# A one-layer macaron transformer on eight cores: whole products in the first gated layer with later loads, and the last head group scored in two parts

## Chip, cores and metric

The kernel runs on one Trainium2 chip, one program on all 8 cores. Each core computes one of the eight sequences, with no traffic between cores. The metric is the device time of the slowest core, in microseconds (us); less is better.

## What is computed

For each core, x is [512, 128] float32. The reference, cut to what matters:

```python
x = x + 0.5 * ffn(layernorm(x))
x = x + attn(layernorm(x))
x = x + 0.5 * ffn(layernorm(x))      # the same weights as the first one

def ffn(x):        # ternary weights, hidden width 512, a scale for each output row
    h = silu(tlin(x, w1)) * tlin(x, w2)          # the gated layer
    h = gelu(tlin(h, h1)); h = gelu(tlin(h, h2)) # two hidden layers, 512 x 512
    return tlin(h, w3)

def attn(x):       # 16 heads of 8, rotary positions, causal softmax
    h = rms_norm(x, norm1_w)
    y = x + softmax(q k / sqrt(8), causal) v @ wo.T
    h2 = rms_norm(y, norm2_w)
    return y + (silu(h2 @ iw1.T) * (h2 @ iw3.T)) @ iw2.T   # inner gated layer
```

## The kernel before

There is no scheduler: each engine's program is written out by hand, and engines wait for each other on semaphores. So the order of the calls in each engine's block is the order of work on that engine. x stands as four tiles of 128 rows; all layers are done in two halves j (256 rows each), and the hidden width in four chunks c of 128. PSUM has 8 banks; a `Ring` fixes for each use which bank it takes and which engine's read gives it free.

**First feed-forward network.** A float32 product is split: activations and weights have a part HI that the fp32r format holds and a rest LO. Since ternary weights have no rest, one fp32r product with HI and one with LO of the activation are enough; the kernel checks that. `dve_low_halves` (L642) takes the maximum of the low 16 bits of each weight tensor, `pe_flag` (L664) sums these over the partitions with a tiny matmul, `dve_flag` writes a flag, and `pe_flag_value` loads it into a TensorE register. The products then stand in an If (inexact, plain float32 products) and an Else (fp32r products), so TensorE branches: in `pe_gated_by_flag` (L279 to L289) once for each chunk, in `pe_hidden` (L361 to L374) too. The gated layer of the first network: x is loaded, VectorE makes mean and variance (L150 to L158), GpSimd the factor (L178), VectorE the normalised tile xn (L187), TensorE transposes it (L245), ScalarE writes HI (L252), VectorE LO (L259), then for each (j, c) two products a and u, Silu on ScalarE (L296), the product with u on VectorE (L318), HI on ScalarE (L302), LO on GpSimd or VectorE (L341). Slots of g and hf are four deep. Then h1 and h2 (16 chunks, each 8 matmuls) and the output `pe_out` (L408).

The weights w1 and w2 go to fp32r by two ScalarE casts (L630), h1 by one GpSimd (L627) and one ScalarE cast, h2 by VectorE. Loads: w1 and the scales from ScalarE's queue, all else from SyncE's, one after the other; each quarter of h1 and h2 waits for an earlier load to land, the loads after them (w3, s3, norms, wa, tables, iw, iw2) for nothing.

**Attention.** Heads go in four groups c of four. For a group: the row maxima (L806 to L823), the scores of ten units u of 512 columns (`pe_scores`, L846), an exp for each unit on ScalarE (`act_exp`, L857), four masks on GpSimd (`pool_mask`, L868), the context product (`pe_context`, L880), its copy (L897), its transposes (L909) and the division (L926, L928). A unit is four times a head's key tile 0 with all 512 queries, four times key tiles 1 and 3 of a head, two times key tile 2 of two heads. The context of group c-1 is made inside group c, after unit 5. The last group's context is made after all its units, front queries (0 to 255) and back queries (256 to 511) in two banks; each half then goes copy (L903), transposes (L917), division, transposes (L942), copy (L947, L951), output product wo (L958), residual (L964). The second norm takes ScalarE's squares (L164), GpSimd's factor, VectorE's xn (L190), transposes and split; then the inner gated layer (L271) and its output, and the second feed-forward network, which follows the first one with all weights in place. `KEEP_CLOCK` counts matmuls with zeros (L688) that keep TensorE busy.

## Time and profile before

| | us |
|---|---|
| three runs: median (lowest to highest) | 152.51 (151.99 to 153.73) |
| the profiled execution | 152.17 |
| its span on the slowest core, core 2 | 150.5 |
| spans of the eight cores | 148.2 to 150.5 |
| busy on core 2: TensorE, ScalarE, VectorE, GpSimd | 129.0, 91.7, 81.8, 35.3 |

The span runs from a core's first instruction to its last; 152.17 - 150.5 = 1.67 us lie around it. "Busy" counts time in which an instruction of that engine is under way. The chain of waits goes back from the last instruction to what released each step; "issue" in it is time in which an engine waited for nothing that the profile shows.

### The profile page before, as it was taken

How to read it: one execution, taken by the hardware profiler on the slowest of the kernel's cores; microseconds unless marked ns; L12 is line 12 of the kernel's file. 1: busy time of each engine (PE TensorE's matmuls, PEld its weight loads, DVE VectorE, ACT ScalarE, POOL GpSimd, SP SyncE). 2: the span in 40 equal slices, each digit the busy share in tenths (PEclk: the TensorE clock that was granted, in tenths of full speed). 3: DMA queues.
4: the chain of work that ended last, by engine and by line, in shares of the span. 5: the costliest groups of instructions: out<-in, count | busy, mean ns of one | idle time of the engine just before them, and what ended most of it. 6: DMA issues, size and time to landing. Idle time of an engine off the chain costs nothing.

```text
span 150.5 us, 3272 instructions; the slowest of 8 cores (148.2 to 150.5 us)
## 1 busy us (share of the span) xinstructions
PE 129.0 (86%) x926; PEld 97.3 (65%) x926; DVE 81.8 (54%) x206; ACT 91.7 (61%) x199; POOL 35.3 (23%) x65
## 2 busy tenths in 40 slices
PE   4784955999987799999999999887799967899993
PEld 1253855999943557567548555444399755899992
DVE  1687646640466759989957931023464767453011
ACT  3328794764255599768848849684353248997520
POOL 5322550000246550002413304140400113300000
PEclk9999699999999999999999999999999999999999
DMA  3685945000000000000000000000000000000002
GB/s 111 205 173 159 162 140 207 4 4 0 0 4 0 2 0 0 7 0 0 2 4 0 0 0 4 0 0 0 0 7 0 0 4 2 4 4 4 4 0 70
DMA packets 2613, 4.85 MB, mean 32 GB/s; under 512 B 672, under 2 KB 1056, under 8 KB 2592
## 3 DMA queue, kind: packets, MB, share of 16 engines
q1 hardware_dynamic: 2304, 4.30, 11.0%
q10 hardware_dynamic: 288, 0.27, 0.6%
q8 instruction: 14, 0.23, 0.6%
q14 instruction: 7, 0.06, 0.1%
HBM read 4.30 MB, written 0.26 MB: 30 GB/s over the span
## 4 chain that ended last, share of the span: by engine, by line
PE 67%; issue 8%; ACT 8%; DMA 8%; DVE 6%; POOL 0%; DVEq 0%; SPq 0%; ACTq 0%; POOLq 0%
PE psum L374 21%; PE psum L846 9%; PE psum L408 7%; PE psum L880 6%; PE psum L806 5%; ACT wide L791 5%; DMA raw_h<-in_ffn_h 4%; PE psum L271 4%; DMA raw_w<-in_ffn_w 3%; PE psum L288 3%; PE psum L779 2%; PE psum L289 2%; PE psum L808 2%; PE psum L729 1%; PE psum L909 1%
## 5 line engine op out<-in xcount | busy, mean ns | idle before, releaser
L374 PE MATMUL psum<-wide,h 128*128 128x256 f32 x256 | 32.1, 286 | 3.6 <-issue 3.6
L374 PEld LDWEIGHTS psum<-wide,h 128*128 128x128 f32 x256 | 31.4, 194 | 4.1 <-issue 4.0
L815 DVE TENSOR_REDUCE neg_max<-psum 128x1 f32<-128x384 f32 (+3 forms) x44 | 25.7, 636 | 4.4 <-PE psum L808 3.9
L857 ACT ACTIVATE place<-psum 128x512 f32<-128x512 f32 x40 | 22.3, 617 | 9.3 <-PE psum L846 8.8
L806 PE MATMUL psum<-wide,qT 128*128 128x512 f32 (+1 forms) x44 | 18.0, 426 | 0.6 <-ACT qT L785 0.4
L868 POOL TENSOR_SCALAR_AFFINE_SELECT place<-place 128x512 f32<-128x512 f32 x16 | 10.0, 635 | 35.1 <-ACT place L857 35.1
L846 PE MATMUL psum<-qT,wide 128*128 128x384 f32 (+2 forms) x64 | 17.9, 356 | 0.3
L688 PE MATMUL psum<-zero 128*128 128x512 bf16 x50 | 14.8, 422 | 2.0 <-DVE ones L1107 2.0
L178 POOL TENSOR_TENSOR ln_factor<-ln_base,exponent 128x2 f32<-128x2 f32 x8 | 5.6, 703 | 34.6 <-DVE ln_base L158 34.3
L398 ACT ACTIVATE hy<-psum,scales 128x256 f32<-128x256 f32 x16 | 7.6, 475 | 8.8 <-PE psum L374 8.6
L288 PE MATMUL psum<-xT,w 128*128 128x256 f32 x32 | 10.0, 336 | 3.3 <-DVE xT L259 1.9
L846 PEld LDWEIGHTS psum<-qT,wide 128*128 128x128 f32 x64 | 10.3, 192 | 3.1 <-issue 2.8
L416 DVE TENSOR_TENSOR x<-x,psum 128x256 f32<-128x256 f32 x6 | 2.5, 422 | 17.3 <-PE psum L408 17.3
L808 PE MATMUL psum<-mask,ident 128*128 128x128 bf16 (+2 forms) x44 | 11.2, 254 | 0.0
L391 DVE TENSOR_TENSOR wide<-g,wide 128x256 fp32r<-128x256 f32 x16 | 6.8, 424 | 6.6 <-ACT g L385 6.6
L288 PEld LDWEIGHTS psum<-xT,w 128*128 128x128 f32 x32 | 6.6, 208 | 5.5 <-issue 5.3
L341 POOL TENSOR_TENSOR wide<-hf,wide 128x256 fp32r<-128x256 f32 x10 | 7.2, 730 | 12.5 <-ACT wide L302 12.5
L806 PEld LDWEIGHTS psum<-wide,qT 128*128 128x128 f32 x44 | 8.3, 189 | 2.6 <-issue 2.3
L688 PEld LDWEIGHTS psum<-zero 128*128 128x128 bf16 x50 | 5.3, 107 | 7.1 <-issue 4.8
L296 ACT ACTIVATE g<-psum,scales 128x256 f32<-128x256 f32 x16 | 7.3, 466 | 3.8 <-PE psum L289 3.5
L880 PE MATMUL psum<-place,V 128*16 128x256 f32 (+3 forms) x144 | 9.6, 404 | 0.0
L318 DVE SCALAR_TENSOR_TENSOR hf<-psum,scales,g 128x256 f32<-128x256 f32 x16 | 7.6, 483 | 3.7 <-ACT g L296 2.8
(106 smaller groups left out, 211.1 us busy)
## 6 DMA issues: line engine op xcount, KB each, us to landing
raw_h<-in_ffn_h SPq DMA_DIRECT2D x4, 512.0 KB, 5.6
place<-in_attn_w SPq DMA_DIRECT2D x2, 256.0 KB, 7.4
raw_w<-in_ffn_w ACTq DMA_DIRECT2D x1, 256.0 KB, 3.8
x<-in_x SPq DMA_DIRECT2D x1, 256.0 KB, 3.4
raw_w<-in_ffn_w SPq DMA_DIRECT2D x1, 256.0 KB, 5.1
w<-in_ffn_w SPq DMA_DIRECT2D x1, 256.0 KB, 8.3
wa<-in_attn_qkvo SPq DMA_DIRECT2D x1, 256.0 KB, 9.4
iw<-in_attn_w SPq DMA_DIRECT2D x1, 256.0 KB, 6.9
```

The lines of the kernel that those rows point to most:

```text
L288: pe.matmul(bank, w[:, cols], self.b.xT[:, j, HI], start=True, stop=False)
L318: self.nc.vector.scalar_tensor_tensor(self.b.hf[:, self.slot(key)], self.ring.bank(("a", "u", j, c), SH), scale[:, c:c + 1], self.b.g[:, s ...
L374: last = pe.matmul(bank, w[:, k, cols], self.b.H[:, j, src, k, dp], start=(k == 0 and dp == HI), stop=(k == KC - 1 and dp == LO))
L408: last = pe.matmul(bank[:, i * P:(i + 1) * P], self.b.hy[:, j, k, i * P:(i + 1) * P], w[:, k, :], start=(k == 0 and i == 0), stop=(k == KC ...
L688: pe.matmul(psum[:, bank, :], zeros.to_broadcast([P, P]), zeros.to_broadcast([P, S]), start=True, stop=True)
L806: pe.matmul(heads, qT[:, c, i * P:(i + 1) * P], kz[:, HG * c + r0:HG * c + r0 + n, 0:width], start=True, stop=False)
L808: pe.matmul(heads[:, :, i * P:width], ident16[:, :], mask16[:, :].unsqueeze(1).to_broadcast([P, n, P]), start=False, stop=True).then_inc(X ...
L815: v.tensor_reduce(neg_max[:, c % 2, i, r0:r0 + n], seen, AX_X, ALU.max, negate=True).then_inc(X.read["dve"], 1)
L846: last = pe.matmul(bank[:, col:col + S - j * P if j != 3 else S], kz[:, HG * c + r, j * P:(j + 1) * P], qT[:, c, j * P:S], start=True, sto ...
L857: act.activation(PT[:, c % 2, u], psum[:, score_bank(n), :], ACT.Exp, scale=SCALE).then_inc(exps, 1)
L868: g.affine_select(out=view, in_=view, compare_op=ALU.is_ge, fill=0.0, base=0, pattern=[[0, HG], [1, P]], channel_multiplier=-1).then_inc(m ...
L880: last = pe.matmul(psum[SLOT * r:SLOT * r + NV, bank, first:past], V[:, j, HG * c + r, :], PT[:, c % 2, u, at + first:at + past], start=(j ...
```

## The change

In the first feed-forward network's gated layer the products are whole: float32 weights times float32 activations, without If and without split, check or cast of w1 and w2 before them. What they need for the second network (check, flag, fp32r copies) is done on VectorE after h1 and on TensorE beside h2. The transposed activations go whole, half 0 by ScalarE, half 1 by VectorE, and half 1 is transposed after chunk 0. GpSimd casts all of h1. The loads of w3 and later wait for h1, then for the first output. In attention the last head group has units of its own: first the front queries of all heads (units 0 to 2), then the back ones; the context of group 2 comes after unit 3, the front context of the last group after unit 5, its transposes after unit 7. Output, residual and squares of the front half come before the back half's. The second half of the inner layer is transposed after three chunks in place of two. Fewer zero matmuls are issued.

```diff
+    def pe_gated_whole(self, pe, j, weights, chunks=range(KC)):
+        self.ring.wait_read(pe, ("xT", "a", j))
+        for c in chunks:
+            for kind, w in zip("au", weights):
+                bank = self.ring.pe_take(pe, ("a", kind, j, c), SH)
+                pe.matmul(bank, w[:, c * P:(c + 1) * P], self.b.xTw[:, j], start=True,
+                          stop=True).then_inc(self.ring.filled, 1)
...
+def split_units():
+    units = [[(r, 0, 0, SH, 0), (r + 1, 0, 0, SH, SH)] for r in range(0, HG, 2)]
+    units += [[(r, 1, P, SH, P * r) for r in range(HG)]]
+    for key in range(NT - 1):
+        units += [[(r, key, SH, S, 0), (r + 1, key, SH, S, SH)] for r in range(0, HG, 2)]
+    return units + [[(r, 3, 3 * P, S, P * r) for r in range(HG)]]
...
+    split = [(0, 0, 2, 0, SH, 2), (1, 2, 1, 0, P, 3), (2, 7, 2, 0, SH, 9), (3, 9, 1, 0, P, 10)]
...
+XT_AFTER = 1
 Y_AFTER = 2
-IY_AFTER = 2
+IX_AFTER, IY_AFTER = 3, 1
+LAST_CONTEXT_AT, LAST_READ_AT, FRONT_AT, FRONT_READ_AT = 3, 4, 5, 6
...
@@ sync
-                sp.dma_start(raw["w2"], ffn_w12[1]).then_inc(loaded["w2"], 16)
-                for (name, (t, k)), landed in zip(pieces.items(), ("w1", "w2", "h1a", "h1b")):
+                sp.dma_start(raw_w1[:, :], ffn_w12[0]).then_inc(loaded["w1"], 16)
+                sp.dma_start(raw_w2[:, :], ffn_w12[1]).then_inc(loaded["w2"], 16)
+                for (name, (t, k)), landed in zip(pieces.items(), ("x", "w1", "h1a", "h1b")):
...
+                A.wait_filled(sp, ("h1", 0, 2))
                 sp.dma_start(w3[:, :, :].rearrange("p k o -> p (k o)"), ffn_w3).then_inc(loaded["w3"], 16)
...
+                A.wait_filled(sp, ("h1", 1, 0))
                 sp.dma_start(wa[:, :], attn_qkvo).then_inc(loaded["wa"], 16)
...
+                A.wait_filled(sp, ("h1", 1, 3))
                 for n in range(2):
                     sp.dma_start(raw[f"iw{n}"], attn_w13[n]).then_inc(loaded["iw"], 16)
+                A.wait_filled(sp, ("y", 0))
@@ scalar
-                act.dma_start(raw["w1"], ffn_w12[0]).then_inc(loaded["w1"], 16)
-                act_weights(act, "w1")
-                act_weights(act, "w2")
-                f1.act_xT(act, "a", 0, None)
-                f1.act_xT(act, "a", 1, None)
+                f1.act_xT_whole(act, 0)
-                f1.act_gated(act, 0, scales[:, 0], {2: lambda: act_weights(act, "h1b")})
+                f1.act_gated(act, 0, scales[:, 0])
...
+                        if c == NG - 1 and u == LAST_READ_AT:
+                            act_context(act, c - 1)
+                        if c == NG - 1 and u == FRONT_READ_AT:
+                            act_last_context(act, 0)
@@ vector
+                for j in range(HALVES):
+                    ln[0].dve_normalise(dve, j, fb.xn[:, j], xh[j], True).then_inc(f1.xn_ready.sem, 1)
+                dve.wait_ge(loaded["scales"], 16)
                 dve_low_halves(dve, "h1a")
...
+                dve_scaled_w3(dve)
+                for name in ("w1", "w2"):
+                    dve_low_halves(dve, name)
+                for name in ("w1", "w2", "iw0", "iw1"):
+                    dve_weights(dve, name)
+                dve_flag(dve, "w")
...
                 dve_last_ctxT(dve, 0)
+                dve_cT(dve, 0)
+                dve_attn(dve, 0)
                 dve_last_ctxT(dve, 1)
-                dve_attn(dve, 0)
                 dve_cT(dve, 1)
+                ln[2].dve_normalise(dve, 0, fb.xn[:, 0], y2h[0], False).then_inc(f2.xn_ready.sem, 1)
                 dve_attn(dve, 1)
@@ tensor
-                pe_flag(pe, "w")
-                f1.pe_xT(pe, "a", 1, ident[:, :])
-                pe_keep_clock(pe, "flag w")
-                inexact_w = pe_flag_value(pe, "w")
+                f1.pe_gated_whole(pe, 0, W12, range(XT_AFTER))
+                f1.pe_xT(pe, "a", 1, ident[:, :])
+                f1.pe_gated_whole(pe, 0, W12, range(XT_AFTER, KC))
+                f1.pe_gated_whole(pe, 1, W12, [0])
                 pe_flag(pe, "h1")
+                f1.pe_gated_whole(pe, 1, W12, [1, 2])
                 inexact_h1 = pe_flag_value(pe, "h1")
+                f1.pe_gated_whole(pe, 1, W12, [3])
...
+                        if c == NG - 1 and u == LAST_CONTEXT_AT:
+                            pe_group_context(pe, c - 1)
+                        if c == NG - 1 and u == FRONT_AT:
+                            pe_front_context(pe)
+                            pe_ctxT(pe, c - 1)
+                        if c == NG - 1 and u == FRONT_READ_AT + 1:
+                            pe_last_ctxT(pe, 0)
...
+                pe.wait_ge(exps, NU * c + 7)
+                pe_context(pe, c, range(NTH), LAST_CTX_BANK[1], (SH, S), 3)
                 pe_cT(pe, 0)
+                masks.wait(pe, (c, 2))
+                pe_context(pe, c, [2], LAST_CTX_BANK[1], (SH, S), 3)
+                pe_wo(pe, 0)
+                masks.wait(pe, (c, 3))
+                pe_context(pe, c, [3], LAST_CTX_BANK[1], (SH, S), 3).then_inc(ctx_done, 1)
                 pe_last_ctxT(pe, 1)
                 pe_cT(pe, 1)
                 pe_wo(pe, 1)
```

## Rows read from the trace of the kernel before

**Rows 1.** Cores: span, mean granted TensorE clock.

```profile
core 2: 150.5 us, clock 0.989
core 3: 149.9 us, clock 0.989
```

**Rows 2.** Timelines, cores 2 and 3: start, duration, engine, line; TensorE enters h1's second half.

```profile
26.54 9.86 PE L374 MATMUL psum<-wide,h 128*128 128x256 f32 x80
...
25.95 1.22 PE L374 MATMUL psum<-wide,h 128*128 128x256 f32 x8 [0.47 <-issue]
```

**Rows 3.** Chain of waits, core 2, in order of time: start, duration, what.

```profile
6.67 6.39 DMA raw_h<-in_ffn_h
...
21.03 3.24 issue
...
26.61 9.79 PE psum L374 x80
36.40 1.79 PE psum L408 x16
```

**Rows 4.** Timeline, core 2, up to the first gated product.

```profile
4.56 0.49 DVE L150 BATCH_NORM_STATS2 ln_stats<-x 128x6 f32<-128x128 f32 x2 [2.75 <-DMA x<-in_x]
...
6.63 0.69 DVE L642 TENSOR_REDUCE inexact<-raw_w 128x1 f32<-128x512 uint16 x1
...
7.23 0.59 DVE L187 TENSOR_SCALAR xn<-x,ln_mv,ln_factor 128x128 f32<-128x128 f32 x2
...
7.97 0.41 PE L245 MATMUL psum<-ident,xn 128*128 128x128 f32 x2 [1.46 <-DVE xn L187]
...
8.48 0.38 ACT L252 ACTIVATE xT<-psum 128x256 fp32r<-128x256 f32 x1 [1.15 <-PE psum L245]
...
8.74 0.24 PE L664 MATMUL psum<-inexact,ones 128*1 128x1 f32 x4
...
10.43 0.39 PE L288 MATMUL psum<-xT,w 128*128 128x256 f32 x1
```

**Rows 5.** Timeline, core 3: x lands; h1 begins.

```profile
5.96 0.49 DVE L150 BATCH_NORM_STATS2 ln_stats<-x 128x6 f32<-128x128 f32 x2 [4.16 <-DMA x<-in_x]
...
20.51 4.10 PE L374 MATMUL psum<-wide,h 128*128 128x256 f32 x32 [0.39 <-issue]
```

**Rows 6.** Stretches, core 2: engines' busy time (count), granted clock, DMA share, GB/s.

```profile
10.40:18.70 8.30, 6.04 (x37) 5.35 (x38) 6.10 (x12) 6.41 (x15) 2.98 (x5) 0.83 0.88 170
15.70:18.70 3.00, 2.84 (x15) 2.58 (x14) 1.69 (x5) 2.47 (x7) 1.25 (x3) 0.53 1.08 151
```

**Rows 7.** DMA queues, core 2: packets, MB, share; from 14 to 21, then 21 to 25.

```profile
q1 hardware_dynamic: 376, 0.80, 74.1%
...
q8 instruction: 2, 0.03, 3.5%
```

**Rows 8.** Timeline, core 2, from the third group's end to the inner layer.

```profile
91.17 4.06 ACT L857 ACTIVATE place<-psum 128x512 f32<-128x512 f32 x8
...
92.43 0.63 POOL L868 TENSOR_SCALAR_AFFINE_SELECT place<-place 128x512 f32<-128x512 f32 x1 [0.74 <-ACT place L857]
...
93.83 2.35 PE L880 MATMUL psum<-place,V 128*16 128x512 f32 x32
...
98.14 1.11 ACT L857 ACTIVATE place<-psum 128x512 f32<-128x512 f32 x2
...
103.20 0.68 PE L958 MATMUL psum<-wa,cT 128*128 128x128 f32 x4
...
105.21 0.68 PE L958 MATMUL psum<-wa,cT 128*128 128x128 f32 x4 [0.68 <-DVE cT L951]
...
106.49 0.48 DVE L190 TENSOR_SCALAR xn<-y,ln_factor 128x128 f32<-128x128 f32 x2
...
108.95 1.67 PE L271 MATMUL psum<-xT,iw 128*128 128x256 f32 x12 [0.55 <-DVE xT L261]
...
112.22 1.49 PEld L271 LDWEIGHTS psum<-xT,iw 128*128 128x128 f32 x12 [0.15 <-issue]
```

More of the change, by code:

```diff
@@ L618, in build @@
         max_hi, max_ready = sem("max_hi"), sem("max_ready")
-        scores, exps, masks = sem("scores"), sem("exps"), sem("masks")
+        scores, exps = sem("scores"), sem("exps")
+        masks = Events(sem("masks"), [step[0:2] for step in mask_steps()])
         ctx_done, ctx_read = sem("ctx_done"), sem("ctx_read")
@@ L871, in build, with pool_mask @@
-        MASKED_BY = {0: 1, 1: 2, 3: 3, 2: 4}
-        def pe_context(pe, c, j, bank=CTX_BANK, first=0, past=S):
-            first = max(first, j * P)
-            pe.wait_ge(masks, HG * c + MASKED_BY[j])
-            for r in range(HG):
-                u, col = next((u, at) for u, unit in enumerate(UNITS) for head, key, at in unit if (head, key) == (r, j))
-                at = col - j * P
-                last = pe.matmul(psum[SLOT * r:SLOT * r + NV, bank, first:past], V[:, j, HG * c + r, :],
-                                 PT[:, c % 2, u, at + first:at + past], start=(j == KEY_ORDER[0]),
-                                 stop=(j == (KEY_ORDER[-1] if past == S else NTH - 1)))
+        def pool_mask(pool, group):
+            for c, key, first, units, at, step, past in mask_steps():
+                if c == group:
+                    pool.wait_ge(exps, NU * c + past)
+                    view = PT[:, c % 2, first:first + units].rearrange("p u s -> p (u s)").rearrange(
+                        "p (n q) -> p n q", q=step)[:, :, at:at + P]
+                    g.affine_select(out=view, in_=view, compare_op=ALU.is_ge, fill=0.0, base=0,
+                                    pattern=[[0, HG], [1, P]], channel_multiplier=-1).then_inc(masks.sem, 1)
@@ new lines, in pe_context @@
+        def pe_context(pe, c, keys, bank=CTX_BANK, cols=(0, S), last_key=KEY_ORDER[-1]):
+            for key in keys:
+                pieces = [(u, piece) for u, unit in enumerate(UNITS[c]) for piece in unit
+                          if piece[1] == key and cols[0] <= piece[2] < cols[1]]
+                for n, (u, (r, _, first, past, at)) in enumerate(pieces):
+                    last = pe.matmul(psum[SLOT * r:SLOT * r + NV, bank, first:past], V[:, key, HG * c + r, :],
+                                     PT[:, c % 2, u, at:at + past - first], start=(key == 0 and n < HG),
+                                     stop=(key == last_key and n >= len(pieces) - HG))
@@ L888, in pe_group_context, with pe_front_context @@
                 pe.wait_ge(ctx_read, c)
-            for key in KEY_ORDER:
-                last = pe_context(pe, c, key)
-            last.then_inc(ctx_done, 1)
+            masks.wait(pe, (c, KEY_ORDER[-1]))
+            pe_context(pe, c, KEY_ORDER).then_inc(ctx_done, 1)
+        def pe_front_context(pe):
+            pe.wait_ge(v_zeroed, 1)
+            masks.wait(pe, (NG - 1, 1))
+            pe_context(pe, NG - 1, range(NTH), LAST_CTX_BANK[0], (0, SH), 1).then_inc(ctx_done, 1)
         def act_context(act, c):
```

180 lines of the change are left out of this document (81 added, 99 removed).

## The prediction

> **What bounds the kernel now.** I read the cores first: core 2 is the slowest with 150.5 us, at a granted clock of 0.989, and core 3 has 149.9 [rows 1]. Then I looked in the timelines for a point after which both cores do the same. It is TensorE's entry into the second half of h1: core 2 is there at 26.54, core 3 at 25.95 [rows 2], so 150.5 - 26.54 = 123.96 and 149.9 - 25.95 = 123.95 us are left. What the first quarter loses or gains on a core comes out whole at its end.
>
> In that quarter the chain of waits of core 2 has two large pieces that are no work: 6.39 us for a load of h1, and 3.24 us of "issue" ahead of h1's second pair of chunks [rows 3]. The timeline shows why the gated layer starts late: x is there at 4.56, but VectorE checks w1 (0.69) before it normalises, and the first product starts at 10.43, 5.87 us after x [rows 4]. On core 3 x is there at 5.96, 1.4 us later, and h1 begins at 20.51, but without the 3.24 us [rows 5]. From x to h1's second half core 2 takes 26.54 - 4.56 = 22.0 us, core 3 20.0.
>
> In the gated layer (10.40 to 18.70) no engine is full: TensorE 6.04, VectorE 6.10, ScalarE 6.41 of 8.30 us. They wait for each other, and from 15.7 TensorE runs at 0.53 of its clock, that is mostly at 1.2 GHz [rows 6]. The DMA engines are 0.88 busy.
>
> The 3.24 us: from 14 to 21 us the queues show data packets alone (74.1% of all engines), the queue of instructions has its two packets between 21 and 25 [rows 7]. TensorE has then just come to a branch of h1, and goes on at 24.27, after them. So I read it as code that came late, behind data. The Trainium skill, page "Runtime: NRT & Kernel Launch", section "Instruction fetch mechanics", says that a taken branch whose target is outside the window of two fetched blocks stalls until it is fetched; by that rule, the trace agrees.
>
> In attention's last group ScalarE's exps set the pace: eight in 4.06 us, about 0.48 each, then the rest ends at 98.14 + 1.11 = 99.25; after it the output products start at 103.20 and 105.21, and the inner layer at 108.95 [rows 8].
>
> **The front, part by part.** I count from x (t, the start of L150).
>
> Start of the products. The check of w1 goes from ahead of xn, which can start at 6.63 instead of 7.23, so transposes and ScalarE's copy come 0.60 earlier: the copy ends at 8.48 + 0.38 - 0.60 = 8.26 [rows 4]. VectorE's LO part, the flag and the second transposes no longer stand ahead of the first product; with 0.15 of latency it starts at 8.4, t + 3.85 instead of t + 5.87.
>
> Length. A plain float32 product is two passes, and its cost is not in this layer's rows. The nearest row: 16 passes of 128 columns in 1.79 us, 0.112 each [rows 3]; with 256 columns twice as much, 0.224, so 0.45 a product. From below, if a fixed part is in it, it can't be less than what the two fp32r products take now, 2 x 0.1224 (80 in 9.79 us, rows 3). I take 0.45: 16 products 7.2 us, against 3.9 for the 32 now. With half 1's transposes 0.41, the flag of h1 0.24 and its load, taken as long again, h1 starts at t + 3.85 + 7.2 + 0.9 = t + 11.95. TensorE now sets the pace: ScalarE loses three casts and VectorE two checks and two LO parts, and both fit into 8.3 us today. Were that cover gone (the checks of h1 waiting for its load), the start would go with the load.
>
> Then 32 matmuls of 0.1224 are 3.92 us, and 0.24 for a flag: h1's second half at t + 16.1.
>
> x itself. w1 leaves ScalarE's queue and stands behind x on SyncE's, so x no longer shares the engines with it. Bounds: 0 and 1.4 us (the two cores' difference); I take 0.7 on core 3 and 0.35 on core 2, as core 2's x has less to gain. Core 3: 5.26 + 16.1 = 21.4; core 2: 4.2 + 16.1 = 20.3. The slowest goes from 26.54 to 21.4, 5.1 us less. In core 3's terms: 2.0 by the earlier start, 0.7 by x, the rest by TensorE no longer waiting or running slow from 15.7 on.
>
> Code. About 8 If bodies are gone, so the edge of a fetched block, now behind h1's second chunk, lies further on, some four chunks by my count of the instructions, in the second half. The block before it is entered early in h1, when the loads of h1 and h2 are nearly done, and w3 and all behind it wait for h1's third chunk. I take no stall; bounds 0 and 3.24 us.
>
> Later loads. On SyncE's queue w3, s3 and norms now stand behind h1's third chunk, wa and tables behind its fifth, iw behind its eighth, iw2 behind the first output. Their readers stand behind all of h1, most behind both outputs; the tight one is iw. It feeds casts that only the inner layer needs, but on VectorE the first output's residual is queued behind them, and TensorE is there after 48 matmuls of h2 (5.9 us) and an output of 1.79, 7.7 us after iw is issued; a load took 6.39 us in the crowd [rows 3]. I cost these at nothing; without that cover it is 1 to 2 us.
>
> Flag of w. Its matmuls go beside h2, 0.24 us on TensorE's path [rows 4]; its load comes where TensorE waits for VectorE's norm, so nothing. Front: -5.1 + 0.2 = -4.9 us.
>
> **The last group, part by part.** In the present times. The context of group 2 goes from behind unit 5 to behind unit 3. It starts now at 93.83; group 2's last mask ends at 92.43 + 0.63 = 93.06 [rows 8], so it can start at 93.15 and take the same 2.3 us, to 95.45: 0.7 sooner. But in the row of eight exps two are group 2's, so only units 0 to 3 run before it, not 0 to 5; unit 4's exp starts at about 95.95. After it come six exps (2.9 us), two copies out of PSUM of about an exp's length (0.9) and two waits, as TensorE is in order: group 2's transposes stand ahead of unit 6, the front's ahead of unit 8, and both wait for a copy (1.1 together, an estimate of one step each). The exps end at 100.9, 1.6 later than 99.25. Two masks of 0.63 follow one another, to 101.9.
>
> A step from engine to engine takes 0.61 here: four of them (xn, transposes, copy, LO) lie between 106.49 and 108.95 [rows 8]. Front half: its division is done before the exps end; TensorE then has the back's first products, to about 101.0, and after the transposes and the copy of the front its wo starts at 102.0, 1.2 sooner than 103.20. Back half: its last product waits for the mask (101.9) and for wo (0.68), to 102.9; copy, transposes, division, transposes, copy are five steps, so its wo starts at 106.0, 0.8 later than 105.21. xn of half 0 now stands ahead of the back's residual, right behind that copy, at 105.9 against 106.49, and the inner layer starts 0.6 sooner, at 108.35. Half 1, however, is transposed behind three chunks, not two: 18 matmuls of 0.1224 end at 110.55, and transposes, copy and LO are three steps, so its products start at 112.4, against 112.22 now. From there TensorE does the same work in another order. So I take 0. Bounds: -0.7 (what the context gains goes through) and +1.6 (the exps' delay goes through).
>
> **Sum.** -4.9 + 0 on the profiled execution: span 145.6, with 1.67 around it 147.3; the median of the runs is 0.3 above the profiled one, so **147.6 us**.
>
> **Rivals.** (a) The code stall stays. The Trainium skill, page "DMA: Bandwidth & Descriptors", section "Queues, rings and completion order", says that an engine takes turns between the queues that have work, packet by packet. By that rule, later loads could not hurry a fetch. Rows 7 speak against it. As a mechanism here: the branch that leaves the fetched block still stops for the 3.24 us of core 2, on the slowest core: 150.8. Chance 0.10.
> (b) The last group costs what the exps lose, +1.6: 149.2. For it: the exps are ScalarE's pace; against: the front's lead takes part of it. 0.20.
> (c) The last group gains the 0.7: 146.9, or 146 with x's whole 1.4. 0.15.
> (d) TensorE falls to 1.2 GHz in the whole products, as it did at 15.7 [rows 6]: a stretch of 3.4 us then does half its work, 1.7 lost; 149.3, with two 151. Against it: TensorE is now nearly full in this layer, before it had pauses there. 0.10.
> (e) Slower than before: the code waits until all data traffic is quiet. In rows 7 it came only when the data were nearly through. With loads now strung out behind h1, the last of them, iw, is issued at about 25 (21.4 and half of h1) and lands up to 6.39 us later, at 31, while the branch stands at about 24, so it stops for 7 us. It decides from 5 us on. 147.6 + 7 = 154.6. Chance 0.05.
> The forecast itself: 0.40.
>
> Range: 145.9 (c with x's bound) to 150.4 (b with x at 0, or one slow stretch on top), 8 in 10. About 1% (1.5 us) is what a measurement of this kernel tells from no change, so faster means under 151.0: forecast, b, c, most of a and d give 0.87; within 1% 0.08 (part of a, d); slower 0.05 (e).
>
> **What would show it.** First whole product at x + 3.9 us; two passes of 0.22; h1 at x + 12 and its second half at 20 to 22 us on all cores; no "issue" over 1 us in h1; the last exp's end 1.6 us later counted from the third group's last context; wo's first start 1.2 earlier and second 0.8 later; 124 us from h1's second half to the end. Wrong would be: products that wait for h1's load, a stall at a branch further on, or an inner layer that starts half 1 later than now.

## The result, and the profile after

The changed kernel takes 150.24 us (median of 10 runs, 149.75 to 150.91) against 153.33 for the kernel before in the same rounds; the ratio is 0.982, 95% interval 0.978 to 0.986. It is faster by 1.8%, inside the range; the forecast, 147.6, would have been 3.7% here (against 153.33). Ratios leave out executions in which the cores of one die ran long at a lower clock, so they differ a little from the quotient of two medians. The profiled execution shows a span of 148.9 us where 145.6 was forecast and 150.5 stood before [rows 1].

The cores of the changed kernel (span, granted TensorE clock):

```profile
core 0: 147.9 us, clock 1.000
core 3: 148.9 us, clock 0.987
core 5: 146.5 us, clock 1.000
```

Before, both cores shown had a clock of 0.989 and differed by 0.6 us [rows 1]. Now most run at the full clock, and core 5 is 2.4 us ahead of core 3. So the next views are those of core 3, which ended last, and of core 5. First the timeline of core 3's front (start, duration, engine, line, what it computes; in brackets the idle time before it and what ended it):

```profile
4.21 0.49 DVE L149 BATCH_NORM_STATS2 ln_stats<-x 128x6 f32<-128x128 f32 x2 [2.41 <-DMA x<-in_x]
8.07 1.10 PE L290 MATMUL psum<-place,raw_w 128*128 128x256 f32 x4 [0.19 <-ACT place L267]
9.22 1.89 PE L290 MATMUL psum<-place,raw_w 128*128 128x256 f32 x8
10.07 1.22 DVE L674 TENSOR_REDUCE inexact<-raw_h 128x1 f32<-128x1024 uint16 x1 [2.18 <-DMA raw_h<-in_ffn_h]
11.21 0.47 DVE L336 SCALAR_TENSOR_TENSOR hf<-psum,scales,g 128x256 f32<-128x256 f32 x1
11.83 1.96 PE L290 MATMUL psum<-place,raw_w 128*128 128x256 f32 x8 [0.71 <-DVE hf L336]
16.02 0.14 DVE L705 TENSOR_SCALAR flag<-psum 1x1 int32<-1x1 f32 x1
17.07 1.10 PE L290 MATMUL psum<-place,raw_w 128*128 128x256 f32 x4 [1.04 <-DVE hf L336]
18.05 4.10 PE L392 MATMUL psum<-wide,h 128*128 128x256 f32 x32
20.34 1.04 ACT L680 ACTIVATE place<-raw_h 128x1024 uint16<-128x1024 uint16 x1
21.38 0.45 ACT L401 ACTIVATE wide<-psum,scales 128x256 fp32r<-128x256 f32 x1
22.51 1.70 PE L392 MATMUL psum<-wide,h 128*128 128x256 f32 x12 [0.19 <-issue]
33.01 2.05 PE L426 MATMUL psum<-w3s,hy 128*128 128x128 f32 x16
```

x is there at 4.21 (5.96 before [rows 5]), the first whole product 3.86 us later, and eight passes take 1.89 us, 0.236 each (0.224 forecast). Then VectorE stands still for 2.18 us: it is to check h1's first half, whose load isn't there, and the first gated multiply is queued behind that check. TensorE's next products wait 0.71 us for that multiply. The pair at 17.07 starts 0.91 us after VectorE has written the flag (16.02 + 0.14). The second half of h1 starts at 22.51 with no wait for code, 3.4 us before its place on this core in the kernel before [rows 2].

The same on core 5, whose load of h1 came in time:

```profile
7.98 1.10 PE L290 MATMUL psum<-place,raw_w 128*128 128x256 f32 x4 [0.19 <-ACT place L267]
8.34 1.22 DVE L674 TENSOR_REDUCE inexact<-raw_h 128x1 f32<-128x1024 uint16 x1 [0.54 <-DMA raw_h<-in_ffn_h]
9.48 0.47 DVE L336 SCALAR_TENSOR_TENSOR hf<-psum,scales,g 128x256 f32<-128x256 f32 x1
15.49 1.10 PE L290 MATMUL psum<-place,raw_w 128*128 128x256 f32 x4 [0.65 <-DVE hf L336]
16.48 4.10 PE L392 MATMUL psum<-wide,h 128*128 128x256 f32 x32
```

The check ran in a gap that VectorE had anyway, and h1 starts 8.50 us after the first product, against 9.98 on core 3. Four cores (0, 3, 4 and 7) have this check wait 1.80 to 2.18 us for its load; on core 6 the check of h1's second half waits (0.58 us), and h1 starts 9.18 us after the first product.

The tail of core 3, timeline and then two stretches (stretch, its length, busy us and count of TensorE, weight loads, VectorE, ScalarE and GpSimd, granted clock, DMA share, GB/s):

```profile
97.32 1.08 ACT L888 ACTIVATE place<-psum 128x512 f32<-128x512 f32 x2 [0.40 <-PE psum L877]
99.65 0.68 PE L988 MATMUL psum<-wa,cT 128*128 128x128 f32 x4
103.94 1.14 PE L988 MATMUL psum<-wa,cT 128*128 128x128 f32 x4 [0.46 <-DVE cT L981]
106.93 2.61 PE L281 MATMUL psum<-xT,iw 128*128 128x256 f32 x18
108.36 0.48 DVE L189 TENSOR_SCALAR xn<-y,ln_factor 128x128 f32<-128x128 f32 x2 [1.35 <-POOL ln_factor L177]
111.17 0.95 PE L281 MATMUL psum<-xT,iw 128*128 128x256 f32 x6 [0.70 <-DVE xT L260]
```

```profile
102.00:104.00 2.00, 0.86 (x5) 0.36 (x4) 1.06 (x5) 0.00 (x0) 0.88 (x2) 1.00 0.00 0
104.00:107.40 3.40, 3.40 (x12) 2.19 (x13) 1.42 (x4) 1.05 (x5) 0.43 (x2) 0.50 0.00 0
```

The exps end at 98.40. The front half's output product comes 1.25 us after that, the back half's 5.54 (before 3.95 and 5.96 [rows 8]). Between them TensorE has little to do, and from 104.0 it runs 3.4 us at 0.50 of its clock, that is at 1.2 GHz; the same product takes 1.14 us instead of 0.68. Of the eight cores only core 3 shows that stretch. Over the profiles of all runs below, 9 cores of 88 show it with the last group as it is here, and none of 40 with the last group of the kernel before. On core 0, without it, the inner layer starts at 106.07 and half 1's products at 110.09, 16.84 and 20.86 us after the first exp of the last group (89.23). On core 3 before, these were 16.82 and 20.11 (108.35 and 111.64 from 91.53).

### The profile page after: what moved, and what is told of

It reads as the page before. It is cut to its first block, busy times and chain, and to the rows that moved or that the text cites. A ratio compares the mean times of both kernels' runs of the same rounds, so it can differ in the third digit from the quotient of the medians.

```text
span 148.9 us, 3255 instructions; the slowest of 8 cores (146.5 to 148.9 us)
## 1 busy us (share of the span) xinstructions
PE 130.1 (87%) x926; PEld 98.3 (66%) x926; DVE 82.3 (55%) x208; ACT 87.6 (59%) x194; POOL 36.1 (24%) x66
## 4 chain that ended last, share of the span: by engine, by line
PE 68%; issue 9%; ACT 9%; DVE 9%; DMA 2%; POOL 1%; DVEq 0%; ACTq 0%; POOLq 0%
PE psum L392 18%; PE psum L426 7%; PE psum L877 7%; PE psum L837 7%; PE psum L905 6%; PE psum L290 4%; PE psum L281 4%; PE psum L810 3%; PE psum L839 2%; ACT wide L822 2%; DMA x<-in_x 2%; PE psum L306 2%; ACT place L888 1%; PE psum L719 1%; DVE hf L336 1%
## 5 line engine op out<-in xcount | busy, mean ns | idle before, releaser
L888 ACT ACTIVATE place<-psum 128x512 f32<-128x512 f32 x40 | 22.6, 610 | 11.1 <-PE psum L877 10.8
L877 PE MATMUL psum<-qT,wide 128*128 128x256 f32 (+3 forms) x72 | 18.0, 338 | 0.5 <-ACT place L888 0.2
L719 PE MATMUL psum<-zero 128*128 128x512 bf16 x42 | 13.6, 447 | 2.0 <-DVE ones L1145 2.0
L877 PEld LDWEIGHTS psum<-qT,wide 128*128 128x128 f32 x72 | 11.0, 192 | 2.4 <-issue 2.1
L434 DVE TENSOR_TENSOR x<-x,psum 128x256 f32<-128x256 f32 x6 | 2.5, 421 | 13.7 <-PE psum L426 13.7
L290 PE MATMUL psum<-place,raw_w 128*128 128x256 f32 x32 | 8.0, 388 | 2.0 <-DVE hf L336 1.7
L822 ACT ACTIVATE wide<-psum,tables 128x512 fp32r<-128x512 f32 x14 | 8.6, 715 | 1.7 <-PE psum L810 1.7
L719 PEld LDWEIGHTS psum<-zero 128*128 128x128 bf16 x42 | 4.7, 113 | 6.8 <-issue 5.1
```

The costliest lines, as they stand in the source:

```text
L290: pe.matmul(bank, w[:, c * P:(c + 1) * P], self.b.xTw[:, j], start=True, stop=True).then_inc(self.ring.filled, 1)
L719: pe.matmul(psum[:, bank, :], zeros.to_broadcast([P, P]), zeros.to_broadcast([P, S]), start=True, stop=True)
L822: last = act.activation(kz[:, HG * c + r], M.bank(("kT", c)), ACT.Copy, scale=rows[:, r:r + 1])
L877: last = pe.matmul(bank[:, at:at + past - first], kz[:, HG * c + r, key * P:(key + 1) * P], qT[:, c, first:past], start=True, stop=True)
L888: act.activation(PT[:, c % 2, u], psum[:, score_bank(n), :], ACT.Exp, scale=SCALE).then_inc(exps, 1)
```

## The experiments

The kernel before ran beside each variant, the changed kernel did not. The median of the kernel before moved between 153.3 and 154.5, so the variants are set beside the changed kernel by their own medians; the ratio behind each is to the kernel before, with its 95% interval (0.4 to 0.8% to either side). So steps of a few tenths of a us between medians are not told apart. Steadier is the span averaged over the eight cores of all runs that count in the ratio: for the kernel before it is 149.4 to 149.6 us in all four sets of rounds of the variants, for the changed kernel 147.7. It is given where it says more.

**The two halves of the change apart.** In the first run the last group is that of the kernel before; in the second only the last group is changed.

```diff
 # e1, against the changed kernel (with all that hangs on it: masks, contexts, order of the output)
-UNITS = [whole_units() for _ in range(NG - 1)] + [split_units()]
+UNITS = score_units()
 # e2, against the kernel before: the reverse
```

> The first network and the loads as in the changed kernel, the last head group and the output layers as in the kernel before. Theory A (the front gains about 3 us and the split of the last group gives back 0.6 us on every core, and 1.5 us on the core whose clock falls in the tail): a median 1 us or more below the changed kernel's, ratio to the kernel before about 0.972 to 0.978, first layer's output ready at 37.2 to 38.8 us as in the changed kernel, and from there to the end 108.7 us, as before. Theory B (the split of the last group costs nothing, and the gain that is missing was never in the front): the same time as the changed kernel within 0.3 us, ratio 0.982.

> The first network and the loads as in the kernel before, the last head group scored in two parts as in the changed kernel. Theory A (the split costs): slower than the kernel before by 0.6 to 1.5 us, ratio 1.004 to 1.010; the last exp ends 9.0 us after the first exp of the last group (7.1 before) and the first product of half 1 of the inner layer comes 20.9 us after it (20.1 before). Theory B (the split costs nothing): ratio 0.998 to 1.002, and half 1's product at 20.1 us after that exp.

e1: 149.96 us, ratio 0.980 (0.974 to 0.985), 0.3 below the changed kernel. e2: 153.94 us, ratio 1.007 (1.000 to 1.014). From the first exp of the last group to the end it is 58.67 us on core 0 of the changed kernel and 58.11 in e1; in e2 58.80, in the kernel before 58.54. So the split costs 0.3 to 0.6 us where 0 was forecast, and the 1 us of e1's theory A was too much; e2's theory A has its steps right (8.99 us to the last exp's end, 20.86 to half 1). Not in these figures is the slow stretch of core 3, which came only with the split. The tail of e1, core 0:

```profile
100.82 0.68 PE L971 MATMUL psum<-wa,cT 128*128 128x128 f32 x4 [0.31 <-ACT cT L960]
102.83 0.68 PE L971 MATMUL psum<-wa,cT 128*128 128x128 f32 x4 [0.68 <-DVE cT L964]
106.58 1.68 PE L281 MATMUL psum<-xT,iw 128*128 128x256 f32 x12 [0.55 <-DVE xT L260]
108.23 3.33 PE L281 MATMUL psum<-xT,iw 128*128 128x256 f32 x24
```

Here half 1 follows half 0 without a wait (24 matmuls in a row). In the changed kernel TensorE stops 0.7 us ahead of half 1.

**The order of half 1 in the inner layer.**

```diff
-IX_AFTER, IY_AFTER = 3, 1
+IX_AFTER, IY_AFTER = 2, 1
```

> The changed kernel with half 1 of the inner layer transposed behind two chunks of half 0 instead of three. In the changed kernel half 1's first product comes 20.86 us after the first exp of the last group, in the front-only version 20.12. Theory A (the back half's norm is late, since its exps end late: xn of half 1 at 107.5 us on core 0, 0.9 us later in its order than in the front-only version): half 1's first product gains 0.2 to 0.4 us by the place and no more, the time within 0.3 us of the changed kernel's. Theory B (the third chunk ahead of the transposes is what delays half 1): it gains 0.6 to 0.8 us and the time falls by 0.4 to 0.6 us.

150.07 us, ratio 0.983 (0.978 to 0.989). Core 0:

```profile
108.43 0.41 PE L244 MATMUL psum<-ident,xn 128*128 128x128 f32 x2 [0.41 <-DVE xn L189]
```

Half 1's first product gains 0.14 us (20.72 after the first exp), and now its transposes wait for the norm. Theory A holds, with a gain still smaller than its 0.2 to 0.4: the order adds little, and the back half's chain stays late behind its exps and its output.

**The later loads, taken out of the changed kernel, and put alone into the kernel before.**

```diff
 # e4, against the changed kernel
-                A.wait_filled(sp, ("h1", 0, 2))
-                A.wait_filled(sp, ("h1", 1, 0))
-                A.wait_filled(sp, ("h1", 1, 3))
-                A.wait_filled(sp, ("y", 0))
 # e9, against the kernel before: the same four lines added; dve_scaled_w3 and the casts of iw0, iw1
 # behind VectorE's loop over h1, and a wait for the norms on ScalarE
```

> The changed kernel without SyncE's four waits ahead of the later loads, which follow the loads of h1 and h2 at once, as in the kernel before. Theory A (the order of the loads takes the stall away: with the queue full of data, the fetch of TensorE's code comes late again): a wait of 2 to 3.5 us at a branch of TensorE between 18 and 22 us on at least one core, a stretch at 1.2 GHz in the front, the time 1 to 3 us longer than the changed kernel's. Theory B (the code is fetched in time because less code stands in the front now that the branches of the first layer are gone): no wait over 0.5 us at a branch, the time within 0.4 us of the changed kernel's.

> The kernel before with nothing of the change but the four waits ahead of the later loads (and what reads those loads moved behind: the scaled w3 and the casts of the inner weights on VectorE). Theory A (the later loads by themselves bring the gain, since without them the changed kernel lost nearly all of it): 2 to 3 us below the kernel before, ratio 0.981 to 0.987. Theory B (the two edits need each other: before, the code of h1's second half was asked for so late that only 0.6 to 0.8 us were lost on most cores and 3.24 us on one): no wait over 0.5 us at a branch, from h1 to the first layer's output 14.3 to 15.0 us on every core, the time 0.5 to 1.5 us below the kernel before, ratio 0.990 to 0.997.

e4: 153.10 us, ratio 1.001 (0.993 to 1.009): without the four waits the whole gain is gone. Six cores stop for 0.98 to 3.24 us at one place, behind h1's fifth chunk. The largest stall is on core 7 (timeline; then its DMA queue of data from 18.5 to 23 us: packets, MB, share of 16 engines; then two stretches of it, read as above):

```profile
17.14 4.09 PE L392 MATMUL psum<-wide,h 128*128 128x256 f32 x32
26.05 6.34 PE L392 MATMUL psum<-wide,h 128*128 128x256 f32 x28 [3.24 <-issue]
```

```profile
q1 hardware_dynamic: 894, 1.00, 64.6%
```

```profile
19.00:20.00 1.00, 1.00 (x11) 1.00 (x10) 0.55 (x2) 1.00 (x3) 0.64 (x1) 1.00 0.18 31
21.00:22.00 1.00, 0.80 (x9) 0.56 (x9) 0.61 (x2) 1.00 (x4) 0.00 (x0) 1.00 1.04 367
```

The changed kernel's queues on core 7 from 18.5 to 21 us:

```profile
q8 instruction: 1, 0.02, 2.4%
q14 instruction: 1, 0.01, 1.4%
```

With the waits, no data move in that stretch, and the packet of q8 comes within it, at 19.61, 1.59 us after h1's start. Without them 894 packets of data pass, and it comes only at 23.47, 6.33 us after h1's start; TensorE goes on at 26.05, at first at half rate (28 matmuls in 6.34 us). That q8 brings TensorE's code is a reading: here TensorE goes on 1.50 us after its packet is through, on core 2 of the kernel before 1.56. This is the stall of [rows 3, 7] again, rival (a)'s, and holding the later loads back takes it away. The Trainium skill, page "DMA: Bandwidth & Descriptors", section "Queues, rings and completion order", has each engine alternate between its queues packet by packet. By that rule code that has been asked for would wait for one packet of data on its engine and no more. The trace does not settle it: the 894 are spread over 16 engines, some 56 on each, the page's packet holds several descriptors, so what the trace counts need not be one, and when the code was asked for is not seen.

e9: 152.28 us, ratio 0.994 (0.991 to 0.998), which is 0.9 us: theory B in size, though from h1 to the first layer's output it takes 15.1 to 15.3 us, not 14.3 to 15.0. No core stops for over 0.5 us at a branch of h1 (the 0.6 to 0.8 us on four cores in the gated layer stand where h1's flag is loaded), but the early part is as it was: x late, and 1.2 GHz in the gated layer. Core 0 of e9 by stretches:

```profile
8.00:11.40 3.40, 1.69 (x9) 0.79 (x10) 2.56 (x9) 0.38 (x1) 1.04 (x2) 0.53 0.64 147
11.40:15.00 3.60, 3.60 (x13) 2.62 (x14) 2.19 (x5) 0.86 (x2) 1.04 (x1) 0.50 0.65 187
```

So the rest of the change without later loads brings nothing, later loads alone 0.6%, and both 1.8%. Why they need each other is argued only: with whole products h1 comes sooner, and its code would then be fetched while the data still move.

**VectorE's checks of h1's weights.** First the one of the first half left out, then both, then both kept but moved later.

```diff
 # e3: a memset in place of the first check; e5: of two columns, in place of both
-                dve_low_halves(dve, "h1a")
+                v.memset(inexact[:, 0:1], 0.0).then_inc(dve_low.sem, 1)
 # e7: both kept; h1a's behind the second gated multiply, h1b's behind the first half's low part,
 # the flag's product and its load behind more products, h2b's check from ScalarE to VectorE
-                f1.pe_gated_whole(pe, 1, W12, [1, 2])
-                inexact_h1 = pe_flag_value(pe, "h1")
                 f1.pe_gated_whole(pe, 1, W12, [3])
+                inexact_h1 = pe_flag_value(pe, "h1")
```

> The changed kernel without VectorE's check of the first half of h1's weights (a memset of one column stands in its place, so the flag no longer sees that half). Theory A (h1 starts late because this check, first in VectorE's program, waits for its load, which lands at 8.0 to 8.4 us on four cores and at 9.95 on the other four): the first gated multiply at about 9.2 us on all cores (10.98 on core 0, 9.64 on core 1 in the changed kernel), h1 starts at 15.8 to 16.2 us on all cores instead of 16.5 to 18.05, and the time falls by 1.3 to 1.8 us, as the slow-loading cores set it. Theory B (the chain of ScalarE and VectorE behind the products is what holds TensorE, with the check or without): h1 starts at most 0.4 us earlier, the time changes by less than 0.4 us.

> The changed kernel without both of VectorE's checks of h1's weights (a memset of two columns stands in their place, so the flag sees neither half). Without the first alone, h1 started 12.5 to 13.7 us after x's statistics, and TensorE's last pair still waited 0.65 to 0.91 us for VectorE's gated multiply. Theory A (the two checks in VectorE's chain, 1.2 us each and each behind its load, are all that separates h1's start from the 11.95 us after x that was forecast): h1 starts 11.5 to 12.1 us after x where no stretch of the front is at 1.2 GHz, the time 0.5 to 1.0 us below the changed kernel's. Theory B (the ring of banks with ScalarE's two passes and VectorE's one per chunk sets the pace of the second half): h1 12.4 us after x or later, the time within 0.3 us.

> The changed kernel with the checks moved on VectorE: the one of h1's first half behind the second gated multiply, that of h1's second half behind the first half's low parts, the flag's product on TensorE behind six more products; and the check of h2's second half from ScalarE to VectorE. Theory A (the place of the checks costs h1's start, and the check on ScalarE, 1.04 + 0.19 us ahead of its first gelu, costs the stage behind it, which ScalarE's pairs of 0.71 us pace): h1 starts about 12.1 us after x (12.4 to 13.8 in the changed kernel), from h1 to the first layer's output 13.9 to 14.4 us in place of 14.95, the time 1.2 to 2.2 us below the changed kernel's. Theory B (VectorE is the engine that is short, and the moved checks delay it as much elsewhere): both figures as in the changed kernel within 0.3 us.

e3: 150.14 us, 0.982 (0.976 to 0.988); e5: 150.26 us, 0.977 (0.969 to 0.984). On the cores where nothing else was wrong h1 started sooner: 12.2 to 12.6 us after x on six cores of e5, against 13.0 to 13.8 on the five late ones of the changed kernel. But the medians stood still, as other cores were late: on two cores of each profile the first products ran at half rate, and there h1 started 13.6 to 14.1 us after x; one of e5's four runs took 148.46. e7: 151.21 us, 0.987 (0.982 to 0.992), 1 us worse than the changed kernel: three cores of its profile had slow first products, and on the other five h1 started 13.5 to 13.7 us after x, not at theory A's 12.1. Core 0 of e7:

```profile
15.54 1.10 PE L290 MATMUL psum<-place,raw_w 128*128 128x256 f32 x4 [0.15 <-DVE hf L336]
16.06 0.14 DVE L705 TENSOR_SCALAR flag<-psum 1x1 int32<-1x1 f32 x1
17.73 2.54 PE L392 MATMUL psum<-wide,h 128*128 128x256 f32 x19 [1.09 <-DVE hf L336]
```

The products end at 16.64, the flag is written at 16.20, and h1 starts only 1.09 us after the products. No bank is missing there. That pointed to the load of the flag into TensorE's register, which stood in that place. The kernel before shows the same step, here on core 3 (VectorE, TensorE):

```profile
17.68 0.15 DVE L674 TENSOR_SCALAR flag<-psum 1x1 int32<-1x1 f32 x1
18.89 0.36 PE L288 MATMUL psum<-xT,w 128*128 128x256 f32 x1 [0.65 <-issue]
```

There the next product comes 1.06 us after the flag, behind 0.65 us in which TensorE waits for nothing that the profile shows.

**The load of h1's flag.**

```diff
+                inexact_h1 = pe.value_load(never[0:1, 0:1])
                 pe_keep_clock(pe, "start")
-                inexact_h1 = pe_flag_value(pe, "h1")
```

> The changed kernel, with h1's branches on a register that TensorE loads once at the start from a memset zero, where it waits for x anyway; the flag of h1 is still computed but not loaded (so h1's inexact path can't be taken). In the changed kernel and in both runs without checks, TensorE's last pair of products started 0.90 to 0.92 us after VectorE had written the flag (15.93 to 16.84 on core 0 of the changed kernel). Theory A (that is the load of the flag into TensorE's register, a step between two products that nothing hides): the pair follows the one before it within 0.2 us unless a bank is missing, h1 starts 0.6 to 0.9 us earlier from x than in the changed kernel (11.5 to 11.8 where h1's load came in time, 12.4 to 13.0 elsewhere), the time falls by 0.5 to 0.9 us. Theory B (the pair waits for a bank, that is for VectorE's gated multiply): h1's start and the time stay within 0.2 us.

150.08 us, 0.981 (0.976 to 0.986). Core 1:

```profile
13.01 2.92 PE L290 MATMUL psum<-place,raw_w 128*128 128x256 f32 x12
14.61 0.14 DVE L706 TENSOR_SCALAR flag<-psum 1x1 int32<-1x1 f32 x1
16.07 4.09 PE L392 MATMUL psum<-wide,h 128*128 128x256 f32 x32
```

The last twelve passes now run without a break, and h1 starts 11.8 us after x here (12.4 on core 1 of the changed kernel). Theory A holds for the mechanism; the median moved by 0.2 only, where 0.5 to 0.9 was expected: in the profiled run the load of h1 came at 10.8 on core 5, and its h1 started 13.5 us after x. The average span fell from 147.7 to 147.0.

**The clock ahead of the products.** The change also shortens the row of keep-clock products at the start from 12 to 10.

```diff
-KEEP_CLOCK = {"start": 10, ...
+KEEP_CLOCK = {"start": 12, ...
```

> The changed kernel with 12 keep-clock products at the start, as in the kernel before, for its 10. Theory A (where x lands at 4.6 us or later, TensorE has stood idle for over 0.5 us behind the tenth product, its clock falls, and the first whole products run at half rate, 2.03 us for four passes against 1.10): no core has a stretch at 1.2 GHz ahead of h1 even where x lands late; the transposes of early cores come 0.3 us later; the median 0 to 0.5 us lower. Theory B (the clock falls for another reason): stretches at 1.2 GHz remain on cores with x at 4.6 us or later, the time is the same or 0.3 us longer.

149.88 us, 0.979 (0.975 to 0.983), no core with slow first products. What they look like, in e1 on core 7 (timeline, then the stretch):

```profile
7.51 0.41 PE L244 MATMUL psum<-ident,xn 128*128 128x128 f32 x2 [1.92 <-DVE xn L186]
8.54 2.04 PE L290 MATMUL psum<-place,raw_w 128*128 128x256 f32 x4
```

```profile
7.80:11.40 3.60, 3.58 (x12) 2.38 (x10) 1.48 (x3) 0.86 (x2) 0.88 (x1) 0.53 0.57 197
```

TensorE had stood idle for 1.92 us, and four passes take 2.04 us instead of 1.10, at a granted clock of 0.53. In the ten profiled kernels with 10 products at the start, 17 cores of 80 show first products of 1.7 to 2.05 us; in the four with 12, none of 32. The profiled execution of the changed kernel happened to have none. Where x lands does not decide it alone, as theory A had it: core 2 of e10, with x at 4.91, kept the full rate, core 0 of e16, with x at 4.22, did not.

**ScalarE's check, and the clock in the tail.**

```diff
 # e11
-        DVE_LOW, ACT_LOW = ["h1a", "h1b", "h2a", "w1", "w2"], ["h2b"]
+        DVE_LOW, ACT_LOW = ["h1a", "h1b", "h2a", "h2b", "w1", "w2"], []
 # e12
-              "last context": 1, "last ctxT": 1, "cT 0": 1, "wo 0": 1, ...
+              "last context": 2, "last ctxT": 2, "cT 0": 2, "wo 0": 2, ...
```

> The changed kernel with the check of h2's second half on VectorE, behind that of the first half and ahead of the last low part, in place of ScalarE. Theory A (the check, 1.04 + 0.19 us ahead of ScalarE's first gelu, delays the stage that ScalarE's pairs pace): ScalarE's first gelu 1.2 us earlier, from h1 to the first layer's output 14.3 to 14.6 us instead of 14.95 on every core, the time 0.4 to 0.6 us lower. Theory B (VectorE's added 1.2 us delays the low parts, and h1's second half with them): 14.9 us or more.

> The changed kernel with two keep-clock products in place of one at each of the four places of the last group. In the changed kernel one core of eight, and one or two in two of the variants, had 3.4 us at 1.2 GHz from 103 to 107 us, after 2 us in which TensorE worked 0.86 us; it then ended 0.9 us later. Theory A (the pauses of the back half's chain let the clock fall, more work in them holds it): no core has such a stretch, the time 0 to 0.5 us lower. Theory B (the added products are in the way of the chain or change nothing): a core with the stretch is still there, or the step from the last exp to the inner layer grows by 0.2 us or more on every core (7.85 in the changed kernel); the time the same or longer.

e11: 149.64 us, 0.981 (0.975 to 0.987). ScalarE's first gelu on core 0 is at 19.58, 2.3 us after h1's start (21.38 and 3.3 on core 3 above), and from h1 to the first layer's output it takes 14.2 us on every core instead of 14.95. The average span falls by 1.0 us, to 146.7, the most of all single variants. e12: 150.27 us, 0.984 (0.979 to 0.988). No core has the slow stretch in the tail, but from the last exp to the inner layer every core takes 8.07 us instead of 7.85, so nothing is won: theory B. That the added products hold the clock is not shown: at 9 cores in 88, eight without the stretch can be chance.

**All together.** e13 is the front of the changed kernel with 12 products at the start and h2's check on VectorE, and the tail of the kernel before; it computes everything. e14 and e15 leave out both checks of h1 and the load of its flag, and start with 12 products, in the changed kernel and in e13.

```diff
 # e14 = changed kernel + e5 + e10 + e6;  e13 = e1 + e6 + e11;  e15 = e13 + e5 + e10
```

> The front and the loads of the changed kernel with 12 keep-clock products at the start and the check of h2's second half on VectorE, and the last group and the output layers of the kernel before. If the split's cost (0.3 to 0.6 us) and the check's (0.5 us) add up as measured apart: 149.1 to 149.6 us, 0.6 to 1.1 below the changed kernel, ratio 0.972 to 0.978. If the slowest core is set by other things (the load of h1's first half, the clock): the same as the changed kernel within 0.3 us.

> The changed kernel without both checks of h1's weights (their columns set to zero), with h1's branches on a register loaded at the start, and with 12 keep-clock products at the start: all three causes found for h1's late start are taken away together (h1's inexact path can't be taken). Taken away one at a time, each moved h1's start on some cores and the median by 0.4 us at most, as another core then ended last. Theory A (the slowest core is late by one of these three, so only all together shows): h1 starts 11.4 to 12.0 us after x on every core, no front stretch at 1.2 GHz, the time 1.0 to 1.6 us below the changed kernel's, 148.6 to 149.2. Theory B (something else, x's own landing or the tail, sets the slowest core): within 0.5 us of the changed kernel.

> The combined version (front of the changed kernel with 12 keep-clock products, h2's check on VectorE, last group of the kernel before), and in it no checks of h1 and h1's branches on a register loaded at the start (h1's inexact path can't be taken). Theory A (load, flag, check on ScalarE, clock and split are together what the forecast left out): 147.0 to 147.9 us, the forecast's 147.6. Theory B (the combined version has already left what made the slowest core late): 148.2 us or more.

e13: 148.48 us, 0.974 (0.969 to 0.980), below both kernels and below the 149.1 to 149.6 expected. e14: 148.41 us, 0.974 (0.969 to 0.979). e15: 147.15 us, 0.964 (0.959 to 0.970). In e14 h1 starts 11.8 to 12.6 us after x on all cores, a little later than theory A's 12.0 at most where x was early, as the two added products then stand ahead of the transposes. e5, e10 and e6 had moved the median by 0.0, 0.2 and 0.4 us one by one; together they move it by 1.8. On the average span the three nearly add up: 147.7 in the changed kernel, 147.1 in e5, 147.0 in e10, 147.6 in e6, so 0.6, 0.7 and 0.2 less, and 146.4 in e14, 1.3 less (all rounded). Each of the three is real on the average core; what hides it is that the time is that of the slowest. The cores of e15, and TensorE's timeline on the slowest of them:

```profile
core 2: 145.5 us, clock 1.000
core 4: 144.8 us, clock 1.000
```

```profile
13.71 2.90 PE L290 MATMUL psum<-place,raw_w 128*128 128x256 f32 x12
16.79 4.09 PE L392 MATMUL psum<-wide,h 128*128 128x256 f32 x32 [0.18 <-POOL wide L359]
20.98 9.85 PE L392 MATMUL psum<-wide,h 128*128 128x256 f32 x80
```

All eight cores are within 0.7 us, and 80 matmuls of h1 and h2 run without a gap, as they did before [rows 3].

## Why the forecast was too low

Its terms, on core 3, against what the profile of the changed kernel has there:

| step | forecast | measured | difference |
|---|---|---|---|
| x's statistics | 5.26 | 4.21 | -1.05 |
| x to first whole product | 3.85 | 3.86 | 0 |
| first product to h1 | 8.1 | 9.98 | +1.9 |
| h1 to its second half | 4.15 | 4.46 | +0.3 |
| second half to first output | 9.7 (as before) | 10.50 | +0.8 |
| first output to the last group's first exp | 55.9 + 0.2 | 56.4 | +0.3 |
| from there to the end | 58.4 | 59.5 | +1.1 |
| span | 145.6 | 148.9 | +3.3 |

- **The start and the rate of the products** were right: 3.86 us from x, 0.236 a pass. x gained more than the 0.7 taken (1.75 on core 3; the bound was 1.4). That was luck: without this 1.05 us the span would have missed by 4.4 us, not 3.3.
- **"TensorE now sets the pace"** of the gated layer is the step that failed. The text named its condition (the checks of h1 waiting for its load) and didn't price it. On four of the eight cores VectorE stands about 2 us at the check until the load lands, and that moves h1 by 1.48 us (9.98 on core 3 less 8.50 on core 5). e5 shows that these late cores lose it with the checks.
- **The flag of h1 "and its load, taken as long again"**, 0.24 us, was mis-sized: from the flag to the next product it is 0.9 us, and without the load h1 starts 0.6 us sooner on cores whose load came in time (e10). The price stood in the trace of the kernel before (1.06 us on core 3, shown with e7).
- **The output of h1** was taken to go on at TensorE's pace. ScalarE's check stands ahead of its first gelu, which starts 3.3 us behind h1 (21.38 and 18.05 on core 3), as it did in the kernel before (23.80 and 20.51): 0.75 us of the 1.1 us in the two rows of h1 (e11). The rest was not traced.
- **Code and later loads.** "No stall" came true, by the second of the two reasons given for it. That the edge of the block lies further on is right (three chunks, by where e4 stops), but e4 stops there all the same; what spares the changed kernel is that the later loads wait. The paragraph on them costed them at nothing and credited them with nothing; without them no gain is left (e4), and alone they bring 0.9 us (e9). Rival (e), code held back by strung-out loads, did not come; rival (a) is what e4 shows without them.
- **The last group** was taken as 0, with rival (b) at +1.6. It costs 0.3 to 0.6, and 0.9 more on a core whose clock falls there. The exps end 1.9 later (1.6 forecast), the first output product comes 0.84 sooner (1.2), the second 1.44 later (0.8; core 0 before and after, from the first exp), and xn of half 0, which stands behind the back half's copy on VectorE, gains nothing: the inner layer starts at the same time, not 0.6 sooner, and half 1 comes 0.7 later.
- **Rival (d)**, a fall to 1.2 GHz, came, in another place than named: in the tail on core 3 of the profiled run (0.9 us), and ahead of the first products on some core of most runs, if half rate is taken for it (on 6 of those 17 cores the record has the lower clock). That the change takes two keep-clock products from the start was in the diff, and the forecast gave it no line.
- **The sum over cores.** The forecast followed two cores and took one's time for all. The load of h1 and slow first products each make some cores late, the load of the flag every core; with all three gone (e15, which also puts back the tail and moves ScalarE's check) the median is 147.15, half a microsecond below the forecast. That it comes so near is in part the surplus of x.
- **The range's ends** do not follow from the terms named for them: (c) with x's whole 1.4 is 147.6 - 0.7 - 0.7 = 146.2, not 145.9, and (b) with x at 0 is 149.2 + 0.7 = 149.9, with a slow stretch on top 149.2 + 1.7 = 150.9; neither is 150.4.

## What to carry to other kernels

A program on eight cores ends with its slowest one. Where several causes each hit some core, taking one away can move the median little (0.0, 0.2 and 0.4 us apart, 1.8 together); so read the single experiments on the cores that the cause hits, or on the average of all cores (0.6, 0.7 and 0.2 apart, 1.3 together). Two edits of one change can need each other, as the whole products and the later loads do here, so ask of each what it does without the other. And before a step is called bound by one engine, price the condition that the text itself names for it: here a check queued ahead of the work, whose load was only just in time.

## What was not expected of the hardware

- The load of a flag into TensorE's register keeps the next product 0.9 to 1.1 us away from the flag's writing or, in e7, where the flag is there already, from the products before it, with nothing else to wait for.
- On core 7 of e4 the packet read as TensorE's code came 6.33 us after h1's start, in the changed kernel 1.59 us. The DMA engines were full in part of that time only: 0.18 busy from 19 to 20 us, 1.04 from 21 to 22. So a lack of room does not explain all of it. When the code was asked for and what holds it stay open.
- On 11 of the 17 cores with slow first products the granted clock reads 1.00 in the stretch, though four passes take 2.0 us instead of 1.10. Why the record doesn't show it is open.
- In the runs without ScalarE's check (e7, e11, e13, e15) the exps from attention's first to the last group's first take 26.7 us on every core, as in the kernel before, in the other variants of the changed front 27.0, with the same work. The cause was not looked for.
